# A transformer block on eight cores: LayerNorm statistics of the residual sum taken from the sum itself, and half of the last product's operand entered as f32

**Profiler page.** One profiled execution on the slowest core, in us unless ns is written; L12 is line 12 of the kernel. 1 busy time (PEld: TensorE's weight loads), 2 busy tenths in 40 slices (PEclk: granted clock), 3 DMA queues, 4 the chain that ended last, 5 costly groups with the idle time before them and its releaser, 6 DMA issues.

```text
span 153.7 us, 5340 instructions; the slowest of 8 cores (152.6 to 153.7 us)
## 1 busy us (share of the span) xinstructions
PE 141.7 (92%) x1971; PEld 105.0 (68%) x1971; DVE 130.9 (85%) x353; ACT 123.3 (80%) x267; POOL 120.7 (78%) x182
## 2 busy tenths in 40 slices
PE   6999898899899999999999999999999999997850
PEld 2343466487678886888789778778896897953630
DVE  2888999998979898989889888979899966888693
ACT  3148889888889988997999799979997999542881
POOL 0468999999859999999999999999898973015372
PEclk9999999999999999999999999999999999999998
DMA  4899467799548861971394059206910000000001
GB/s 133 180 199 220 116 157 167 153 225 239 155 132 189 190 159 23 213 157 61 67 219 98 4 114 216 52 0 143 208 37 0 4 4 0 4 0 0 6 0 68
DMA packets 12858, 16.57 MB, mean 108 GB/s; under 512 B 1760, under 2 KB 8416, under 8 KB 12832
## 3 DMA queue, kind: packets, MB, share of 16 engines
q1 hardware_dynamic: 12688, 16.16, 45.7%
q10 hardware_dynamic: 144, 0.07, 0.1%
HBM read 5.60 MB, written 0.26 MB: 38 GB/s over the span
## 4 chain that ended last, share of the span: by engine, by line
PE 45%; POOL 21%; DVE 12%; ACT 8%; DMA 6%; issue 6%; POOLq 1%; SPq 0%; DVEq 0%; ACTq 0%
POOL p_lo L1331 15%; PE st_ps L741 6%; PE st_ps L743 4%; PE s_ps L713 4%; PE o_ps L773 4%; DMA qs_all<-q_hi 4%; PE o_ps L777 4%; PE o_ps L774 3%; PE s_ps L715 3%; DMA x_sb<-xk 2%; ACT p_hi L947 2%; PE misc_ps L597 2%; DVE bst L1021 2%; PE misc_ps L613 2%; PE misc_ps L610 2%
## 5 line engine op out<-in xcount | busy, mean ns | idle before, releaser
L1331 POOL TENSOR_TENSOR p_lo<-p_f,p_hi 128x448 f16<-128x448 f32 (+1 forms) x73 | 76.2, 1068 | 5.0 <-ACT p_hi L947 4.7
L1103 DVE TENSOR_REDUCE part_max<-s_ps 128x1 f32<-128x512 f32 (+1 forms) x80 | 53.9, 684 | 0.9
L944 ACT ACTIVATE p_f<-st_ps 128x448 f32<-128x448 f32 (+1 forms) x80 | 46.4, 580 | 8.7 <-PE st_ps L744 8.2
L947 ACT ACTIVATE p_hi<-st_ps 128x448 f16<-128x448 f32 (+1 forms) x80 | 46.6, 583 | 0.0
L741 PE MATMUL st_ps<-qs_all,ks_all 128*128 128x512 f16 (+7 forms) x128 | 32.9, 285 | 0.6 <-ACT p_hi L947 0.3
L773 PE MATMUL o_ps<-v_ext,p_hi 128*128 128x65 f16 x300 | 32.9, 192 | 0.2 <-POOL p_lo L1331 0.2
L774 PE MATMUL o_ps<-v_ext,p_hi 128*128 128x64 f16 x300 | 33.0, 193 | 0.0
L777 PE MATMUL o_ps<-v_ext,p_lo 128*128 128x65 f16 x300 | 29.9, 194 | 0.0
L773 PEld LDWEIGHTS o_ps<-v_ext,p_hi 128*128 128x128 f16 x300 | 27.8, 98 | 2.2 <-POOL p_lo L1331 0.4
L743 PE MATMUL st_ps<-qs_all,ks_all 65*128 65x448 f16 (+6 forms) x112 | 29.1, 274 | 0.0
L774 PEld LDWEIGHTS o_ps<-v_ext,p_hi 128*128 128x128 f16 x300 | 26.1, 97 | 2.3
(11 more groups left out here) (221 smaller groups left out, 331.5 us busy)
## 6 DMA issues: line engine op xcount, KB each, us to landing
ks_all<-k_hi SPq DMA_DIRECT2D x14, 256.0 KB, 3.1
qs_all<-q_hi SPq DMA_DIRECT2D x14, 192.0 KB, 3.3
ks_all<-k_lo SPq DMA_DIRECT2D x14, 128.0 KB, 3.0
qs_all<-aux_q SPq DMA_DIRECT2D x3, 384.0 KB, 5.8
qs_all<-q_hi SPq DMA_DIRECT2D x14, 64.0 KB, 3.1
qs_all<-q_lo SPq DMA_DIRECT2D x14, 64.0 KB, 2.8
ks_all<-aux_k SPq DMA_DIRECT2D x3, 256.0 KB, 7.2
x_sb<-xk SPq DMA_DIRECT2D x2, 256.0 KB, 3.8
```

The lines of the kernel that those rows point to most:

```text
L944: nc.scalar.activation(p_f[:, j, 0:SLOT_WIDTH[j]], scored, ACT.Exp)
L947: nc.scalar.activation(slot_part(p_hi, h, j), scored, ACT.Exp).then_inc(exp_done, 1)
L1103: nc.vector.tensor_reduce(part_max[:, h % 2, cols], s_ps[:, n % 2, 0:len(parts) * keys].rearrange("p (i k) -> p i k", k=keys), AX_X, ALU.m ...
L1331: gp.tensor_tensor(slot_part(p_lo, h, j), p_f[:, j, 0:SLOT_WIDTH[j]], slot_part(p_hi, h, j), ALU.subtract).then_inc(lo_done["pool"], 1)
```

**Old kernel.**

- time, median of 3 runs (lowest to highest): 155.25 us (155.14 to 155.26)
- the profiled execution: its time / its span on the slowest core: 155.5 us / 153.7 us
- spans of the eight cores: 152.6 to 153.7 us
- busy share of the span: PE, DVE, ACT, POOL: 92%, 85%, 80%, 78%
- last product of y ends / first statistics of y start: 135.7 us / 135.8 us
- last store issued / its transfer done: 151.6 us / 153.4 us
- 119 to 123 us of the span: PE, ACT, POOL busy, of 4 us: 3.8, 3.7, 3.8
- the tail's second `x1T_lo` (VectorE), start to end: 144.40 to 144.82 us
- `centre_own`'s subtraction on GpSimd, at 119.4 us: 1.06 us
- one silu, one `h_hi` of the tail on ScalarE: 0.38 us, 0.40 us (0.34 us apart)
- granted TensorE clock, 133 to 151 us: 1.00

**Computes.**

```python
x = x + layernorm(attention(layernorm(x), wq, wk, wv, wo))     # 4 sequences x 1024 x 128, 16 heads of 64, causal
x = x + layernorm(ffn(layernorm(x), w_gate, w_up, w_down))     # hidden 384, int32 weights / 127

def ffn(x):
    h = silu(x @ (w_gate / 127).T) * (x @ (w_up / 127).T)
    return h @ (w_down / 127).T

def layernorm(x, eps=1e-5):
    return (x - mean(x)) / sqrt(var(x) + eps)
```

**Modification.** The precomputed variance of x, its centring and the covariances are gone. u is now formed with x itself, and its mean and variance are taken by `bn_stats` over u. All four blocks of the normalised sum are made by VectorE, where ScalarE made two. The two halves are interleaved on every engine. Both `x1T_hi` products of a block of gate and up stand ahead of the wait for `x1T_lo`. For the first half h is still split (all three low parts now on GpSimd); for the second half h enters the product with w_down as f32, against an f32 copy of w_down that ScalarE makes during head 13. The idle products change from 18, 4, 0 and 3 to 22, 2 and 1.

```diff
+DOWN_WHOLE = ("st", 13, 4)
...
-KEEP_WARM = (18, 4, 0, 3)
-H_LOW_DVE = 4
...
-OWN = {("st", HEADS - 4, i): ("stats", i) for i in range(BLOCKS)} | {("st", HEADS - 3, 0): ("moments", 0)}
-OWN_CENTRE = ("st", HEADS - 3, 2)
...
+        f_whole = sb("f_whole", [P, HID], F32)
...
             def x1_transposes(m):
-                pe.wait_ge(act_normed[m], 1)
-                pe.wait_ge(dve_normed[m], 1)
-                transposes(misc_ps[:, m, :], [x1n[:, 2 * m + c, :] for c in range(2)]).then_inc(x1_turned, 1)
+                for c in range(2):
+                    i = 2 * m + c
+                    pe.wait_ge(dve_normed, i + 1)
+                    last = transposes(misc_ps[:, m, c * P:(c + 1) * P], [x1n[:, i, :]])
+                last.then_inc(x1_turned, 1)
 
             def gate_up(m, hb):
 
                 n = m * HB + hb
-                if hb == 0:
-                    pe.wait_ge(x1T_lo_done, m + 1)
+                pe.wait_ge(x1T_hi_done, m + 1)
                 if n >= 4:
                     pe.wait_ge(h_done, n - 3)
-                for w in range(2):
-                    o, wf = ffn_bank(n)[:, w * TOK:(w + 1) * TOK], fT[:, w, hb * P:(hb + 1) * P]
-                    mm(o, wf, x1T_hi[:, m, :], start=True, stop=False)
-                    last = mm(o, wf, x1T_lo[:, m, :], start=False, stop=True)
+                parts = [(ffn_bank(n)[:, w * TOK:(w + 1) * TOK], fT[:, w, hb * P:(hb + 1) * P]) for w in range(2)]
+                for w, (o, wf) in enumerate(parts):
+                    mm(o, wf, x1T_hi[:, m, :], start=(w == 0), stop=False, skip_group_check=True)
+                if n == 0:
+                    keep_warm(1)
+                pe.wait_ge(x1T_lo_done, m + 1)
+                for o, wf in parts:
+                    last = mm(o, wf, x1T_lo[:, m, :], start=False, stop=True, skip_group_check=True)
                 last.then_inc(gate_up_ready, 1)
 
-            def down(m):
-
-                for hb in range(HB):
-                    n, wf = m * HB + hb, fT[:, 2, hb * P:(hb + 1) * P]
-                    pe.wait_ge(h_hi_done, n + 1)
-                    for c in range(2):
-                        mm(z_tok(m)[c], h_hi[:, m, hb, c * P:(c + 1) * P], wf, start=(hb == 0), stop=False)
-                    if n == H_LOW_DVE:
-                        pe.wait_ge(h_lo_by_dve, 1)
-                    else:
-                        pe.wait_ge(h_lo_by_pool, H_LOW_POOL.index(n) + 1)
-                    for c in range(2):
-                        last = mm(z_tok(m)[c], h_lo[:, m, hb, c * P:(c + 1) * P], wf, start=False, stop=(hb == HB - 1))
-                last.then_inc(z_ready, 1)
+            def down_parts(hb):
+
+                pe.wait_ge(h_hi_done, hb + 1)
+                for c in range(2):
+                    mm(z_tok(0)[c], h_hi[:, 0, hb, c * P:(c + 1) * P], fT[:, 2, hb * P:(hb + 1) * P], start=(hb == 0), stop=False)
+                pe.wait_ge(h_lo_by_pool, hb + 1)
+                for c in range(2):
+                    last = mm(z_tok(0)[c], h_lo[:, 0, hb, c * P:(c + 1) * P], fT[:, 2, hb * P:(hb + 1) * P],
+                              start=False, stop=(hb == HB - 1))
+                if hb == HB - 1:
+                    last.then_inc(z_ready, 1)
+
+            def down_whole(hb):
+
+                pe.wait_ge(h_done, HB + hb + 1)
+                pe.wait_ge(f_whole_made, 1)
+                for c in range(2):
+                    last = mm(z_tok(1)[c], h_f[:, 1, hb, c * P:(c + 1) * P], f_whole[:, hb * P:(hb + 1) * P],
+                              start=(hb == 0), stop=(hb == HB - 1))
+                    if hb == HB - 1:
+                        last.then_inc(z_ready, 1)
 
...
             pe.wait_ge(f_cast, 3)
-            for m in range(2):
-                keep_warm(KEEP_WARM[2 * m])
-                x1_transposes(m)
-                keep_warm(KEEP_WARM[2 * m + 1])
-                for hb in range(HB):
-                    gate_up(m, hb)
-            down(0)
-            down(1)
+            keep_warm(22)
+            x1_transposes(0)
+            keep_warm(2)
+            gate_up(0, 0)
+            x1_transposes(1)
+            gate_up(0, 1)
+            gate_up(0, 2)
+            gate_up(1, 0)
+            gate_up(1, 1)
+            gate_up(1, 2)
+            down_parts(0)
+            down_parts(1)
+            down_whole(0)
+            down_parts(2)
+            down_whole(1)
+            down_whole(2)
...
+            def down_whole():
+
+                act.wait_ge(f_in, 48)
+                nc.scalar.copy(f_whole[:, :], f_int[:, 2, :]).then_inc(f_whole_made, 1)
...
+                    if item == DOWN_WHOLE:
+                        down_whole()
...
-            def x1_norm(m):
-
-                act.wait_ge(bias_made, m + 1)
-                nc.scalar.activation(x1n[:, 2 * m, :], u_sum[:, 2 * m, :], ACT.Identity, bias=bias[:, m:m + 1],
-                                     scale=rstd[:, 4 + m, 0:1]).then_inc(act_normed[m], 1)
-
             def x1_whole(i):
 
-                act.wait_ge(mean_left, 1)
-                nc.scalar.activation(x1[:, i, :], u_sum[:, i, :], ACT.Identity, bias=left[:, i:i + 1]
-                                     ).then_inc(x1_done, 1)
+                act.wait_ge(u_done, i + 1)
+                act.wait_ge(left_made, i // 2 + 1)
+                if i % 2 == 0:
+                    act.wait_ge(x1_turned, i // 2 + 1)
+                nc.scalar.activation(x1n[:, i, :], u_sum[:, i, :], ACT.Identity, bias=left[:, i:i + 1]).then_inc(x1_done, 1)
 
...
-            x1_norm(0)
             x1T_high(0)
             silu(0, 0)
-            x1_norm(1)
+            x1T_high(1)
             silu(0, 1)
+            h_high(0, 0)
             silu(0, 2)
-            x1T_high(1)
-            for hb in range(HB):
-                h_high(0, hb)
-            for hb in range(HB):
-                silu(1, hb)
-            for hb in range(HB):
-                h_high(1, hb)
-            for i in range(BLOCKS):
-                x1_whole(i)
+            h_high(0, 1)
+            silu(1, 0)
+            h_high(0, 2)
+            silu(1, 1)
+            silu(1, 2)
+            x1_whole(0)
+            x1_whole(1)
+            x1_whole(2)
+            x1_whole(3)
             z_minus(0)
             z_minus(1)
...
+            def y_left(m):
+
+                dve.wait_ge(rstd_done[2 + m], 1)
+                stt(out=left[:, 2 * m:2 * m + 2], in0=mv[:, 2 + m, 0:2, 0], scalar=-1.0, in1=rstd[:, 2 + m, 0:2],
+                    op0=ALU.mult, op1=ALU.mult).then_inc(left_made, 1)
+
+            def sum_stats(i):
+
+                dve.wait_ge(u_done, i + 1)
+                nc.vector.bn_stats(bst[:, 4 + i // 2, i % 2, :], u_sum[:, i, :]).then_inc(stats_done[4 + i // 2], 1)
...
+            def whole_sum(i):
+
+                dve.wait_ge(rstd_done[2 + i // 2], 1)
+                stt(out=u_sum[:, i, :], in0=y_tok(i // 2)[i % 2], scalar=rstd[:, 2 + i // 2, i % 2:i % 2 + 1],
+                    in1=xo_sb[:, i, :], op0=ALU.mult, op1=ALU.add).then_inc(u_done, 1)
+
+            def x1_norm(i):
+
+                m, c = divmod(i, 2)
+                dve.wait_ge(u_done, i + 1)
                 dve.wait_ge(rstd_done[4 + m], 1)
-                dve.wait_ge(u_done, m + 1)
-                ts(bias[:, m:m + 1], shift[:, 2 * m:2 * m + 1], rstd[:, 4 + m, 0:1], -1.0, ALU.mult, ALU.mult
-                   ).then_inc(bias_made, 1)
-                ts(x1n[:, 2 * m + 1, :], u_sum[:, 2 * m + 1, :], shift[:, 2 * m + 1:2 * m + 2], rstd[:, 4 + m, 1:2],
-                   ALU.subtract, ALU.mult).then_inc(dve_normed[m], 1)
+                ts(x1n[:, i, :], u_sum[:, i, :], mv[:, 4 + m, c, 0:1], rstd[:, 4 + m, c:c + 1], ALU.subtract, ALU.mult
+                   ).then_inc(dve_normed, 1)
...
             dve.wait_ge(y_done, PAIRS + 1)
-            dve.wait_ge(own_centred, 1)
-            dve.wait_ge(own_var_made, 1)
-            stats(2, y_tok(0))
-            covariance(0)
-            variance(2, 2, ATT_EPS)
-            covariance(1)
-            stats(3, y_tok(1))
-            covariance(2)
-            moments(3, 2)
-            partial_variance(0)
+            dve.wait_ge(xo_in, 16)
+            y_stats(0)
+            y_stats(1)
+            y_stats(2)
+            y_moments(0)
+            y_stats(3)
+            padded(2, 2, ATT_EPS)
+            y_moments(1)
             padded(3, 2, ATT_EPS)
-            sum_variance(0)
-            covariance(3)
-            sums(0)
+            whole_sum(0)
+            whole_sum(1)
+            sum_stats(0)
+            sum_stats(1)
+            y_left(0)
+            sum_moments(0)
+            whole_sum(2)
+            padded(4, 2, EPS)
+            whole_sum(3)
+            sum_stats(2)
+            sum_stats(3)
+            y_left(1)
+            sum_moments(1)
             x1_norm(0)
-            partial_variance(1)
-            sum_variance(1)
+            padded(5, 2, EPS)
+            x1_norm(1)
+            x1_norm(2)
             x1T_low(0)
-            sums(1)
```

(130 more changed lines are left out.)

2 lines of the change are left out of this document (removed).

**Predicted.** No engine was taken as full behind y; a chain passing between VectorE, ScalarE, TensorE and GpSimd sets the time. Front and middle gain almost nothing, heads zero, the end 0.9 us: 155.25 - 0.9 = 154.35 us, range 153.6 to 155.2.

**After the run.** Faster: a run takes 1.2% less time than it did.

| | before | after |
|---|---|---|
| time, median (lowest to highest) | 155.25 us (155.14 to 155.54) | 153.59 us (153.47 to 153.71) |
| ratio, 95% interval | | 0.988 (0.985 to 0.991) |
| the profiled execution: time / span of the slowest core | 155.5 / 153.7 us | 153.5 / 151.4 us |
| granted TensorE clock in the tail | 1.00 | 1.00 |

The kernel is faster by 1.66 us by the medians, which is 1.1%; the ratio, taken between executions side by side, says 1.2% (0.9 to 1.5).

What follows compares the result with a forecast made beforehand.

Steps and rivals of the forecast that it cites:

- So the front and the middle together gain almost nothing: Tail from y to the last h: the last block of h ends at about 147.1 us, against 147.23 before.
- ScalarE's chain of some ten instructions of 0.36 us: Middle of the tail: the new interleaving keeps ScalarE in one chain, ending the last h at about 147.1 us.
- Second half's `x1T_lo` ready 0.55 us sooner: Front of the tail: the second half's `x1T_lo` is ready at about 144.25 us instead of 144.8.
- First half's `x1T_lo` 0.65 us later: Front of the tail: VectorE's new order starts it at about 142.05 us instead of 141.39.
- The new order behind the transposes: Middle of the tail: `x1T_hi` products no longer wait for `x1T_lo`, returning part of 0.65 us; ScalarE runs one chain.
- f32 products at the end: Behind the last h: z about 0.5 us later, second half's statistics near 148.1 us, limited by VectorE; 0.9 us saved.
- Zero for the heads, within 0.3 us: Heads' pipeline: ScalarE's added 0.51 us copy against 1.06 us leaving GpSimd and the statistics of x leaving; net zero.

**Why the forecast was too small.**

The forecast was 154.35 us (153.6 to 155.2), a gain of 0.9 us, nearly all of it behind the last h. Measured were 153.59 us. The main cause of the measured outcome is VectorE's new order at the front of the tail, on top of the lighter statistics: the second half's residual sums and their statistics run while GpSimd makes the first half's root, and both of its sums and the first of its normalised blocks now stand ahead of the first half's `x1T_lo`. The second half's u was normalised 0.99 us sooner, and the last h ended 0.98 us sooner, counted from each core's first statistics of y. With only that order put back to one half after the other, every operation of the new kernel kept, the second half's u and the last h came 1.1 us later again, both 0.1 us behind those of the kernel before. Within the tail that order alone cost 1.08 us, of the 1.70 us that the whole change gains there; the rest of the tail's gain is the f32 product's (0.55 us with that part alone). The kernel's time with the order put back was that of the kernel before (ratio 1.000, 0.998 to 1.002); why it rose by more than 1.08 us is told at the end of this section.

- **"So the front and the middle together gain almost nothing": wrong, this is the step that failed.** The forecast let the front end with the first half's `x1T_lo` and the middle be one chain on ScalarE, and put the last h at 147.1 us on the time scale of the profile before: 11.31 us behind the first statistics of y, a gain of 0.13. It came at 10.47, a gain of 0.98. The path was the right one, and both of its terms were sized too large; together they are the whole 0.84 us. The first `x1T_lo` was forecast 6.26 us behind y's statistics and came at 5.97 (0.29 us). From its start to the end of the last h the forecast had 5.05 us (142.05 to 147.1) and 4.50 were measured (0.55 us), nearly all of it ScalarE's chain.
- **ScalarE's chain of some ten instructions of 0.36 us: the right chain, too slow.** From the first silu (141.88) to the last (ends 144.97) ScalarE ran ten instructions without a pause in 3.09 us, where ten of 0.36 are 3.6. That it has no pause is what the new front gives: with the front by halves it waited 0.71 us in the middle for the second half's transposes. The second half's u is in time by a little only: the transposes end 0.10 us ahead of the copy that reads them.
- **Second half's `x1T_lo` ready 0.55 us sooner: right in direction, too small.** It came 0.98 us sooner (8.61 against 7.64 us, start to start). The forecast did not ask what had set the last h before the change, which was this late second half.
- **First half's `x1T_lo` 0.65 us later: right in direction, too large.** It came 0.37 us later (5.97 against 5.61 us). One part of it: three statistics of y in a row took 0.69 us, 0.2 us from one to the next, where 0.25 was charged.

ScalarE's instructions after the change, from the second silu on, eight from 142.54 to 144.97 us, 0.30 us each:

```profile
142.54 0.38 ACT L1001 ACTIVATE silu_f<-s_ps 128x256 f32<-128x256 f32 x1
...
142.82 0.40 ACT L1006 CAST h_hi<-h_f 128x256 f16<-128x256 f32 x1
...
143.12 0.39 ACT L1001 ACTIVATE silu_f<-st_ps 128x256 f32<-128x256 f32 x1
...
143.42 0.41 ACT L1006 CAST h_hi<-h_f 128x256 f16<-128x256 f32 x1
...
144.31 0.66 ACT L1001 ACTIVATE silu_f<-s_ps 128x256 f32<-128x256 f32 x2
```

An instruction takes 0.38 to 0.41 us, and the next begins about 0.1 us before it ends. The Trainium skill's page "ScalarE: Activation LUTs", section "What ACT_TABLE_LOAD costs", says that back-to-back ACTIVATEs overlap by about 93 ns; the trace agrees: the two silus of the last row, 0.38 us each, took 0.66 us together, an overlap of 0.10.

- **The new order behind the transposes (silu and `h_hi` in turn, `x1T_hi` products ahead of the wait): brings nothing by itself.** With it on top of the f32 product, and the front left as it was, the ratio stayed 0.998 and the last h was not sooner (11.54 against 11.44 us): there ScalarE stood still for 0.53 us until the second half's u was transposed. Whether it gives something together with the new front, where ScalarE has no pause, no run shows.
- **f32 products at the end: right in size, in part by luck.** Forecast was 1.0 us from the last h to the second half's statistics, limited by VectorE, which first owes those of the first half; it was 1.11 us, against 1.77 before, and VectorE had no pause ahead of them. But z was not complete 0.5 us behind the last h, as forecast from two products, but 1.13 us behind it (145.48 to 146.61), since four products stood behind the last h; the two limits nearly coincide. The f32 product alone on the old kernel gave 0.55 us in the tail; there all six products stood behind the first half's and TensorE was the limit. Splitting h again in the new kernel cost 0.66 us in the tail (154.68 us, ratio 0.996). A product took 0.26 to 0.28 us, not the 0.22 us of a transposition. The Trainium skill's page "FP8 and Floating Point Precision", section "TensorE Precision Notes", says that true FP32 makes 4 passes through the array; the trace shows two records for each product, which does not show the passes, and 0.26 us a product against 0.055 us from start to start of f16 products of the same size (144.21, 144.27, 144.33 us in the changed kernel), between four and five times as long, which fits them.
- **Zero for the heads, within 0.3 us: right, as the difference of two small terms.** Heads 12 and 13 together took 12.97 us before and 12.88 after, a gain of 0.09. The f32 copy of w_down on ScalarE (0.51 us long) costs 0.14 us there: with the f32 product alone they took 13.10. The statistics of x and their centring, put back into the changed kernel, cost 0.23 us there (13.11), and its time was 153.69 us, ratio 0.989 against 0.988.

Was it the order or the lighter statistics? Last result, in us behind y's first statistics; all four kernels have the f32 product and the new order behind the transposes:

| | one half after the other | second half moved ahead |
|---|---|---|
| old statistics (covariances) | 15.28 | 14.77 |
| statistics of the sum itself | 15.16 | 14.08 |

Along the rows, the order gives 0.51 us with the old statistics and 1.08 us with the new ones. Down the columns, the new front gives 0.12 us and 0.69 us. The columns are not quite one edit: with the old statistics the second half's sums and normalised blocks were moved ahead of the first `x1T_lo`; with the new ones its sums stand ahead of it in both cells, and what was moved are its sums and statistics, ahead of the first half's normalised blocks, and one normalised block, ahead of the first `x1T_lo`. The rows also differ in who makes the normalised blocks and in GpSimd's order of the roots. So the table shows that the new front gives next to nothing (0.12 us) in the order of halves, and that an order gives something with either; how the 0.69 us divide between the statistics and the rest it does not show. The trace shows why the order counts for more with the new statistics: with the old ones VectorE has a covariance and the first half's sums to do while GpSimd makes the first half's root, the new ones leave it standing still for 0.88 us unless the second half's work is put there.

The times of two variants rose by more than their tails. With h split back the tail grew by 0.66 us and the time by 1.1 to 1.2 us; with the front by halves 1.08 us and 1.7 to 1.9. A typical core does not show this: averaged over the executions, the span of the median core was 151.1 us for the changed kernel, 151.8 with h split back (0.7 more) and 152.3 with the front by halves (1.2 more), against 152.9 for the kernel before. So on its median core the kernel with the front by halves is still 0.55 us faster than the kernel before. The rest lies in single late cores (the slowest was 0.9 us above the median core with the front by halves and 0.7 with h split back, against 0.5 for the changed kernel and 0.6 before) and in the time outside the spans, which varied between 1.8 and 2.2 us from kernel to kernel. In the profiled executions the latest core of either variant lost its time early in the heads: it took 15.0 and 14.9 us for heads 2 and 3 (between 36 and 51 us), where most cores took 13.4, and there its TensorE waited 1.4 and 1.3 us for one transfer into `qs_all`. From head 4 to the first statistics of y all 16 cores of these two executions took the same 85.6 to 85.8 us. No edit touched the code of heads 2 and 3. Why such waits fell on these two variants more often, or whether it is chance, stays open. Nor was the number of idle products (22, 2, 1) tried on its own; the granted clock was 1.00 in the tail before and after.

**What to carry over.**

In a tail that passes between engines in two halves, cost the half that ends last, from its first wait to its last, and look for the time in which its engine stands still for the other half's small operation on another engine. Work that is merely removed from such an engine gave little here (0.12 us) until the order filled the waits (another 1.08); so try the order as well, since it adds no operation. Ask also what sets the end of the chain before the change, and not only what will set it after. Count from a mark on each core, not from the start of the span, when the gain is smaller than the spread of the cores: such marks showed 0.14 and 0.23 us in the heads that the times could not.

**What the runs showed of the hardware.**

- An f32 product of 128x128 by 128 columns shows as two records and took 0.26 us in a row of six (12 records in 1.56 us), where two f32 transpositions of the same size took 0.44 us, 0.22 each.
- Instructions on ScalarE of 0.38 to 0.41 us that alternate between PSUM and SBUF sources started every 0.30 us, while three `h_hi` in a row took 1.07 us with h split back, 0.33 us from start to start.
- The same tail took the same time to within 0.02 us on all eight cores (14.07 to 14.09 us after the change), while the moment at which the cores entered it differed by about 1 to 2 us within one execution. With the front by halves 1.6 us of the latest core's delay arose in heads 2 and 3, with a wait of 1.4 us on one transfer.
